# Transposing the next pair's h by VectorE blocks and DMAs instead of TensorE, with x's statistics on ScalarE

### What is the reference?

```python
def block(x, adj, W_lang, W_grav, W_V, W_O, gate_logit, log_sigma, bias):
    h = relu(layernorm(x))
    z_l, z_g, v = h @ W_lang.T, h @ W_grav.T, h @ W_V.T
    zn = z_l / max(norm(z_l), 1e-8)
    A_l = max(zn @ zn.T, 0) * not_eye
    d2 = max(sq(z_g) + sq(z_g).T - 2 * z_g @ z_g.T, 0)
    A_g = exp(-d2 / (2 * exp(log_sigma) ** 2)) * not_eye
    K = s * rownorm(A_l * adj) + (1 - s) * rownorm(A_g * adj)   # s = sigmoid(gate_logit)
    x = x + (K @ v) @ W_O.T
    h = relu(layernorm(x))
    return x + einsum('bnf,nm->bmf', h, adj * adj) + bias
```

### What does the change do?

The 16 TensorE transposes of the next pair's h are taken out of the loop; pair 0 keeps its own. x of the next pair is loaded with its rows dealt to the partitions by quarters of 32, ScalarE writes h over it, VectorE transposes h in 32x32 blocks (four instructions of 128x512), and 16 DMAs of 32 partitions each carry the blocks to the partitions where hT wants them, in 512-byte runs. They write into the buffer that held y's high part, and so wait for the Gram products. ScalarE then halves hT from SBUF, one 128-row quarter at a time, and VectorE forms the low part. The statistics of the next pair's x come from two passes of ScalarE with its accumulator (a sum, then squares of the deviations) and four small GpSimd operations, in place of VectorE's batch-norm instructions. x for the residual is loaded a second time by DMA, in place of a GpSimd copy. The four convolutions stand together at the end of a pair, their finishing additions come after the last split of v, and the splits of hT come before it. Cut to its core:

```diff
+    Q = 32
+    x_quarters = x.rearrange("(p g) (k c j) d -> p (g k) j c d", g=GP, k=NC, j=Q)
...
-        H_TURNED = {0: (gram[0][0], 0), 1: (gram[0][1], 0), 3: (gram[1][0], 1)}
-        PLACES += [place for place in TURNS_AND_OUTPUTS if place[0] != "hT_lo" or place[1] not in H_TURNED]
-
-
-        Y_SPARE = {("yl_lo", 3): (gram[1][1], ("hT_lo", DC, 0, DC)), ("yg_lo", 1): (gram[0][1], ("hT_lo", DC, 0, 2)),
+        PLACES += [("out_ready", j) for j in range(4)]
+
+        Y_SPARE = {("yl_lo", 3): (gram[1][1], ("hT_lo", DC, 0, DC)),
                    ("yg_lo", 3): (gram[1][1], ("yl_lo", DC, 0, DC))}
...
         x_in = [sb(f"x_in{i}", [P, C, D]) for i in range(2)]
+        x_next, blocks = x_in
+        turned_blocks = blocks[:].rearrange("p c d -> p (c d)").rearrange("p (b c j) -> p b c j", c=C, j=Q)
...
-        hT = hi_lo("hT", [P, DC, C * P])
-        y = hi_lo("y", [P, 2, DC, C * P])
+
+        turns = [sb(f"turns{i}", [P, 2, DC, C * P], F32R) for i in range(2)]
+        y_low = sb("y_low", [P, 2, DC, C * P], F32R)
+        hT_of = [[turns[par][:, a] for a in range(2)] for par in range(2)]
+        y_of = [[turns[1 - par][:], y_low[:]] for par in range(2)]
...
+            def load_by_quarters(p):
+                for a in range(C):
+                    sp.dma_start(x_next[a * Q:(a + 1) * Q, :, :], x_quarters[p][a]).then_inc(S[f"ld_x_{a}"], 16)
+
+            def load_rows(p):
+
+                for c in range(C):
+                    after(sp, f"st_out_{c}", 16, p, 16)
+                    sp.dma_start(x1[:, c, :], x_pairs[p][:, c, :]).then_inc(S[f"ld_r_{c}"], 16)
+
+            def move_blocks(p, par):
+
+                after(sp, "turned", C, p - 1, C)
+                after(sp, "mm_q", C, p - 1, C)
+                for a in range(C):
+                    for b in range(C):
+                        sp.dma_start(f(hT_of[par][1])[b * Q:(b + 1) * Q, :, a * P:(a + 1) * P],
+                                     turned_blocks[a * Q:(a + 1) * Q, b::C].rearrange("p m c j -> p m (c j)")
+                                     ).then_inc(S[f"moved_{a}"], 16)
...
+                if first:
+                    sp.wait_ge(S["h_ready"], C)
+                else:
+                    after(sp, "turned", C, p - 1, C)
+                load_by_quarters(p + 1)
+                if not first:
+                    load_rows(p - 1)
+                move_blocks(p + 1, 1 - par)
...
-            def turn_h_chunk(p, j):
-                if j == 0:
-                    after(pe, "h_ready", C, p + 1, C)
-                if j in H_TURNED:
-                    dst, b = flat(H_TURNED[j][0]), H_TURNED[j][1]
-                    after(pe, "kl_mask", GP, p, b + 1)
-                    after(pe, "y_lin", GP, p, b + 1)
-                else:
-                    dst = bank("hT_lo", j, p)
-                for c in range(C):
-                    mm = pe.transpose(dst[:, c * P:(c + 1) * P], h[:, c, j * P:(j + 1) * P], ident[:])
-                mm.then_inc(S["mm_t"], 1)
...
-                for name, j in TURNS_AND_OUTPUTS:
-                    if name == "hT_lo":
-                        turn_h_chunk(p, j)
-                    elif not first:
+                project_v(p, par, (2, 3), first)
+                if not first:
+                    for j in range(C):
                         convolve(p, j, passes)
...
+            def halve(p, par, quarters):
+                for a in quarters:
+                    rows_a = slice(a * P, (a + 1) * P)
+                    after(act, f"moved_{a}", 16 * C, p - 1, 16 * C)
+                    act.activation(hT_of[par][0][:, :, rows_a], f(hT_of[par][1])[:, :, rows_a], ACT.Copy,
+                                   scale=0.5).then_inc(S["hT_hi"], 1)
+
+            def normalise_h(p, cs=range(C)):
                 after(act, "norm0", 1, p, 1)
-                after(act, "mm_t", DC, p - 1, DC)
-                if not (isinstance(p, int) and p < 2):
-                    after(act, "h1_lo", C, p - 2, C)
+                to = h if isinstance(p, int) and p == 0 else x_next
+                for c in cs:
+                    act.activation(to[:, c, :], x_next[:, c, :], ACT.Relu, bias=nm0[:, c:c + 1],
+                                   scale=rs0[:, c:c + 1]).then_inc(S["h_ready"], 1)
+
+            def sum_x_next(p):
+
+                for a in range(C):
+                    after(act, f"ld_x_{a}", 16, p, 16)
+                    after(act, f"moved_{a}", 16 * C, p - 2, 16 * C)
                 for c in range(C):
-                    act.activation(h[:, c, :], x_in[par][:, c, :], ACT.Relu, bias=nm0[:, c:c + 1],
-                                   scale=rs0[:, c:c + 1]).then_inc(S["h_ready"], 1)
+                    act.activation(blocks[:, c, :], x_next[:, c, :], ACT.Copy, accum_out=sum_x[:, c:c + 1]).then_inc(S["x_summed"], 1)
+                after(act, "x_mean", 1, p - 1, 1)
+                for c in range(C):
+                    act.activation(blocks[:, c, :], x_next[:, c, :], ACT.Square, bias=less_mean[:, c:c + 1],
+                                   accum_out=sum_dev[:, c:c + 1]).then_inc(S["dev_summed"], 1)
...
+                    sum_x_next(p + 1)
                     copy_q(p, (0,))
-                    normalise_h1(p - 1)
-                    copy_q(p, (1, 2, 3))
-                normalise_h(p + 1, 1 - par)
+                    normalise_h(p + 1, (0, 1))
+                    copy_q(p, (1,))
+                    normalise_h(p + 1, (2, 3))
+                    normalise_h1(p - 1, (0,))
+                    copy_q(p, (2,))
+                    normalise_h1(p - 1, (1, 2))
+                    copy_q(p, (3,))
+                    normalise_h1(p - 1, (3,))
                 split_hi(p, "mm_v", "v_lo", v[0], "v_hi", (0,))
                 copy_sq_rows(p)
                 clamp_distance(p, 0)
                 clamp_distance(p, 1)
                 split_hi(p, "mm_v", "v_lo", v[0], "v_hi", (1,))
+                halve(p + 1, 1 - par, (0, 1))
                 gauss(p, 0)
                 gauss(p, 1)
-                split_hi(p, "mm_v", "v_lo", v[0], "v_hi", (2, 3))
-                halve(p + 1, "mm_t", lambda j: ring_bank("hT_lo", j))
+                split_hi(p, "mm_v", "v_lo", v[0], "v_hi", (2,))
+                halve(p + 1, 1 - par, (2, 3))
+                split_hi(p, "mm_v", "v_lo", v[0], "v_hi", (3,))
...
+            def twice_rest(p, par, quarters):
+
+                for a in quarters:
+                    rows_a = slice(a * P, (a + 1) * P)
+                    after(dve, "hT_hi", DC, p, a + 1)
+                    dve.scalar_tensor_tensor(out=hT_of[par][1][:, :, rows_a], in0=f(hT_of[par][0])[:, :, rows_a], scalar=-2.0,
+                                             in1=f(hT_of[par][1])[:, :, rows_a], op0=ALU.mult, op1=ALU.add).then_inc(S["hT_lo"], 1)
+
+            def turn_blocks(p):
+                for c in range(C):
+                    after(dve, "h_ready", C, p, c + 1)
+                    dve.transpose(turned_blocks[:, :, c, :], x_next[:, c, :].rearrange("p (b i) -> p b i", i=Q)).then_inc(S["turned"], 1)
...
-                    load_statistics(p + 1, 1 - par, range(C))
                     shift(q, mv1, rs1, nm1, "rstd1", "norm1")
-                    mean_variance(p + 1, st0, mv0, "stat0", "var0")
+                    turn_blocks(p + 1)
                     split_h1(q, (0, 1))
-                    shift(p + 1, mv0, rs0, nm0, "rstd0", "norm0")
-                    split_h1(q, (2, 3))
                 diagonals(p, 0)
                 diagonals(p, 1)
                 mask_cosine(p, 0)
                 mask_cosine(p, 1)
+                if not first:
+                    split_h1(q, (2, 3))
                 split_lo(p, "v_hi", "v_lo", v, "v_lo", (0,))
                 distance(p, 0)
                 distance(p, 1)
                 split_lo(p, "v_hi", "v_lo", v, "v_lo", (1,))
                 sum_cosine(p)
                 factor_l(p)
+                twice_rest(p + 1, 1 - par, (0, 1))
                 split_lo(p, "v_hi", "v_lo", v, "v_lo", (2,))
+                twice_rest(p + 1, 1 - par, (2, 3))
+                split_lo(p, "v_hi", "v_lo", v, "v_lo", (3,))
+                if not first:
+                    finish(q)
...
+            def normals_twice(p):
+                after(pool, "x_summed", C, p - 1, C)
+                standing_alone(pool)
+                pool.tensor_scalar(less_mean[:], sum_x[:], -1.0 / D, None, ALU.mult).then_inc(S["x_mean"], 1)
+                after(pool, "dev_summed", C, p - 1, C)
+                standing_alone(pool)
+                pool.tensor_scalar(ve0[:], sum_dev[:], 0.25 / D, 0.25 * LN_EPS, ALU.mult, ALU.add).then_inc(S["rstd0"], 1)
                 after(pool, "rstd0", 2, p, 1)
                 pool.tensor_tensor(rs0[:], ve0[:], neg_half[:], ALU.pow).then_inc(S["rstd0"], 1)
+                after(pool, "rstd0", 2, p, 2)
+                pool.tensor_tensor(nm0[:], less_mean[:], rs0[:], ALU.mult).then_inc(S["norm0"], 1)
...
-            def move_x(q, par):
```

(160 more changed lines are left out.)

78 lines of the change are left out of this document (31 added, 47 removed).

### Where does the old version spend its time?

The page is one execution under the profiler, slowest core; times in us unless marked ns, Lnnn a source line. Parts: engine busy times, 40 slices in busy tenths (PEclk is TensorE's granted clock), DMA queues, the critical chain, the costliest instruction groups (busy, mean ns, idle before and its releaser), DMA issues.

```text
span 820.8 us, 12650 instructions
## 1 busy us (share of the span) xinstructions
PE 809.4 (99%) x3980; PEld 675.4 (82%) x3980; DVE 605.5 (74%) x1681; ACT 397.5 (48%) x706; POOL 253.4 (31%) x295
## 2 busy tenths in 40 slices
PE   8999999999999999999999999999999999999996
PEld 7888888888888888888888888888888888888884
DVE  4846868777786777777677777767777776777666
ACT  4735364453536445353644535364453536445452
POOL 1001051523315152331614323161432416133433
PEclk9999999999999999999999999999999999999999
DMA  8101003020020203002030200202020020201002
GB/s 282 52 1 52 1 1 103 2 103 0 32 70 0 102 0 102 0 24 78 0 102 0 102 0 13 89 0 102 0 91 12 2 100 0 102 0 51 1 1 104
DMA packets 22323, 38.53 MB, mean 47 GB/s; under 512 B 2464, under 2 KB 4768, under 8 KB 22304
## 3 DMA queue, kind: packets, MB, share of 16 engines
q1 hardware_dynamic: 22016, 37.76, 13.5%
q10 hardware_dynamic: 288, 0.52, 0.2%
HBM read 21.50 MB, written 16.78 MB: 47 GB/s over the span
## 4 chain that ended last, share of the span: by engine, by line
PE 95%; DVE 2%; ACT 1%; issue 0%; DVEq 0%; POOL 0%; POOLq 0%
PE ring L259 38%; PE gram L259 21%; PE ring L335 9%; PE gram L335 5%; PE gram L337 4%; PE ring L337 4%; PE gram L363 3%; PE gram L315 2%; PE rows L371 2%; PE gram L418 2%; PE gram L291 1%; PE ring L315 1%; DVE st L786 1%; PE rows L526 0%; PE ring L280 0%
## 5 line engine op out<-in xcount | busy, mean ns | idle before, releaser
L610 ACT ACTIVATE q_sb<-gram 128x512 f32<-128x512 f32 x64 | 38.0, 594 | 159.0 <-PE gram L259 159.0
L259 PE MATMUL ring<-w_vo_hi,hT_hi 128*128 128x512 f32 x256 | 104.1, 406 | 0.0
L259 PE MATMUL ring<-w_vo_half,hT_lo 128*128 128x512 f32 x256 | 100.4, 392 | 0.0
L259 PE MATMUL ring<-w_vo_lo,hT_hi 128*128 128x512 f32 x256 | 100.3, 392 | 0.0
L259 PE MATMUL gram<-y_hi,hT_hi 128*128 128x512 f32 x256 | 99.7, 389 | 0.0
L259 PE MATMUL gram<-y_hi,hT_lo 128*128 128x512 f32 x256 | 99.7, 389 | 0.0
L259 PE MATMUL gram<-y_lo,hT_hi 128*128 128x512 f32 x256 | 99.6, 389 | 0.0
L567 ACT ACTIVATE y_hi<-ring 128x512 fp32r<-128x512 f32 x86 | 51.3, 598 | 81.9 <-PE ring L337 71.8
L1161 POOL COPY x<-x_in 128x512 f32<-128x512 f32 x60 | 36.7, 614 | 157.2 <-DMA out<-x 156.5
L764 DVE TENSOR_TENSOR y_lo<-ring,y_hi 128x512 fp32r<-128x512 f32 x86 | 58.9, 686 | 34.5 <-ACT y_hi L567 34.3
L1129 POOL TENSOR_SCALAR c_ve<-mv 128x4 f32<-128x4 f32 (+1 forms) x17 | 4.3, 251 | 256.0 <-DVE mv L797 255.9
(11 more groups left out here) (219 smaller groups left out, 1920.5 us busy)
## 6 DMA issues: line engine op xcount, KB each, us to landing
x_in<-in_x SPq DMA_DIRECT2D x64, 256.0 KB, 3.0
out<-x SPq DMA_DIRECT2D x58, 256.0 KB, 2.0
kernels<-in_w_lang_t SPq DMA_DIRECT2D x2, 512.0 KB, 4.8
x<-in_w_grav_t SPq DMA_DIRECT2D x2, 512.0 KB, 6.7
x_in<-in_w_v SPq DMA_DIRECT2D x1, 1024.0 KB, 9.9
q_sb<-in_w_o_t SPq DMA_DIRECT2D x1, 1024.0 KB, 12.0
out<-x_in SPq DMA_DIRECT2D x4, 256.0 KB, 3.6
out<-x ACTq DMA_DIRECT2D x2, 256.0 KB, 3.8
```

Of the source, the lines that this page charges most:

```text
L259: mm = pe.matmul(dst, lhs(a, t), rhs(b, t), start=(t == 0 and (a, b) == passes[0]), stop=(t == terms - 1 and (a, b) == passes[-1]))
L610: act.activation(q_sb[:, c, :], GRAMS[c], ACT.Copy).then_inc(S["q_copied"], 1)
```

### How long did it take before?

| | before |
| --- | --- |
| median of 3 runs | 822.41 us |
| the profiled execution, its own time | 822.51 us |
| its span in the profile | 820.8 us |
| TensorE matmul busy | 809.4 us, 99% of the span |
| VectorE busy | 605.5 us, 74% |
| ScalarE busy | 397.5 us, 48% |
| GpSimd busy | 253.4 us, 31% |
| chain of work that ended last | PE 95%, DVE 2%, ACT 1% |
| DMA bytes | 38.53 MB, mean 47 GB/s |

### What happened to the run time?

Run time stayed within half a per cent, down by 0.26%.

The changed kernel takes 820.22 us, the median of 12 runs (819.42 to 820.87), against 822.31 us of the kernel before on the same chips (821.56 to 822.58). The ratio is 0.9974 with a 95% interval of 0.9966 to 0.9983: faster by a quarter of a per cent, where 803 us were forecast. The profiled execution took 819.7 us, its span is 818.0 us.

A forecast was written before the change was run, and what follows sets the result against it. TensorE was taken to bound the kernel throughout. From 822.4 us, 27 for the transposes came off and 8 of new waiting (6 over the pairs, 2 for the first) went on: about 803 us, range 795 to 824.

The forecast's parts named there:

- TensorE bounds the kernel, and its transposes cost 1.8 us in a pair: TensorE, before the next y: removing the transposes of the next pair's h saves about 1.8 us per pair, about 27 us.
- New waiting of 0.3 to 0.5 us in each pair: Convolutions at a pair's end: TensorE waits for the last split of v, behind four hT splits; 6 us in all.
- The moves take 8 to 10 us and are done in time: DMAs after the Gram products: 1 MB moved by about 456, ahead of the last split of v at 460.33.
- moves of 32 partitions at half the rate: DMA moves, slower case: hT some 4 us late every pair, 60 us against 27, about 855 us; slower overall given 0.21.
- About 2 us once for the first pair: First pair: it has no convolution to hide the moves, so about 2 us of new waiting, once.
- The sum: Whole kernel: 822.4 less 27 for the transposes plus 8 of new waiting, about 803 us.
- ScalarE has room for the two statistics passes: ScalarE during attention and Gram products: eight more passes over 128x512, an estimated 6 us per pair; busy only 48%.
- VectorE's exchange of statistics for block transposes: VectorE in each pair: its statistics give way to four block transposes of like size.

### Why was the prediction wrong?

**The main cause.** The change moved VectorE's last two splits of h1 (a split forms the low part of 128 rows of an operand; h1 is the second layer norm's output, which the convolution takes) to a place where GpSimd adds the bias at the same time. There one of the two takes 1.78 us instead of 0.69, in each of 14 pairs, ahead of the splits of v that the convolutions wait for. With GpSimd's bias additions cut to one column, and VectorE's order left as the change has it, each split took at most 0.69 us and the kernel 804.6 us in one run, against 820.22 us; with the two splits put back ahead of the instructions that take the Gram products' diagonals, where no addition runs beside them, none took more than 0.75 us and the kernel took 805.82 us. 14 pairs at 1.09 us are 15.3 us (all splits of h1 together took 55.4 us, and 40.0 with the additions cut down), most of the 17.2 us by which the forecast of 803 us missed.

**Why two engines at once.** In the kernel after, GpSimd's four additions started at 403.70, while the first of the two splits, begun at 403.42, was under way; the first took 0.68 us, the second 1.78. Both splits read two operands from SBUF, and so does the addition. The splits of v at 405.72 and 409.31, of the same size but with an operand in PSUM, took 0.68 and 0.69 us, the first of them while the additions ran. The Trainium skill, page "SBUF — State Buffer", section "Who interferes with whom", states that a VectorE instruction with two SBUF inputs contends with a GpSimd instruction that reads SBUF, that the contention is an exclusive lock on a shared port pair, and that the order of issue decides which of the two is blocked. The trace agrees: a split alone is 0.69 us, an addition alone about 1.3, and 1.78 us is a split that waits for most of an addition first; the two additions that began while a split was under way took 1.55 and 1.73 us, the other two 1.27 and 1.29. The runs show the overlap and its price; that the port pair is the reason is not shown by a run of its own. The same section of the Trainium skill puts DMAs outside that contention; with 4 of the 16 moves the long split was still 1.78 us, which agrees too.

**TensorE bounds the kernel, and its transposes cost 1.8 us in a pair.** Right. With the additions cut down the kernel came to 17.7 us below the kernel before, with the first pair's loss still in it, and TensorE's span from v to the next y fell from 17.44 us in the kernel before (399.36 to 416.80) to 15.82, where taking out 1.84 us of transposes would give 15.60. In the changed kernel it fell to 16.90 only.

**New waiting of 0.3 to 0.5 us in each pair.** This is the step that failed: it measured 1.30 us, nearly all of it ahead of the second and third convolution. The prediction looked for it in the right place, the last split of v in VectorE's queue, but counted only the four splits of hT that were put ahead of it, and gave no sum for its 0.3 to 0.5 us. It did not speak of the two splits of h1, though the diff moves them too, and so had no term for what they meet at their new place. Without the overlap 0.22 us of waiting is left (15.82 less 15.60), a little under what was forecast. Moving the four splits of hT behind the finishing additions, with the splits of h1 left where the change put them, gave 816.05 us: the waits for the splits of v went, but TensorE then waited for the mixing of the attention kernels, and from the start of y to the attention product it took 13.43 us instead of 12.68.

**The moves take 8 to 10 us and are done in time.** The forecast was short by about 2 us, but in the later pairs the moves are done in time: 16 are issued in 10.4 us and each lands 2.1 us after its issue, about 12 us in all, and a single halving of hT, in the second pair, waited for one (0.47 us). With 4 of the 16 moves TensorE's waits for the splits of v in the loop stayed at 8.5 us. So the strongest way to a slower end, moves of 32 partitions at half the rate, did not happen.

**About 2 us once for the first pair.** Too low. The first pair's next y started 3.9 us later than before and its fourth chunk 5.0 us later, although that pair lost 1.7 us of transposes as well (77.36 to 79.02 in the kernel before), so the new loss there is 6.7 us. The reason given, the moves with no convolution to hide them, is only a part: ScalarE waited 1.92 us for the last of them, with VectorE's last split of v behind the halved hT, but with 4 of the 16 moves TensorE's wait of 3.7 us ahead of y still was 2.5. The rest is VectorE's queue: its block transposes could start only at 65.66, when ScalarE's h came, and the diagonals behind them at 68.41 instead of 64.88; TensorE waited 1.05 us for the diagonals alone. After 4 us nearly idle TensorE then ran 5 us at a granted clock of 0.66, a mean of 1.2 and 2.4 GHz.

**The sum.** Against the forecast of 803 us, the long split adds 15.3 us, the first pair 4.7 us (6.7 less 2), and the rest of the waiting was 3 us (14 at 0.22) instead of 6. That is 17.0 us of the 17.2 by which the forecast was too low; the 0.22 us is read from one pair.

**ScalarE has room for the two statistics passes.** Right: ScalarE went from 397.5 to 473.8 us busy, 5.1 us in each of 15 pairs where 6 were forecast. Its copies of the Gram products still waited for TensorE (57.8 us in all, 159.0 before), and TensorE waited for them once, 0.5 us, as in the kernel before. VectorE's exchange of statistics for block transposes cost nothing either: its busy time went from 605.5 to 606.2 us, although its splits of h1 grew by about 14 us (41.7 to 55.4).

### What carries over to other kernels?

When an operation is moved in an engine's queue, look up what the other engines do at the new time, and price it by what it meets there: here a VectorE operation with both inputs in SBUF took 1.78 us beside a GpSimd operation that reads SBUF, and 0.69 us alone. When a large piece of work leaves the bounding engine, every queue that feeds it has that much less time, so count the whole chain ahead of each wait (here diagonals, masks, splits, distances, clamps, splits of v), and not only what the diff adds at its end. The least, median and greatest duration of one operation over all pairs (681, 693, 1782 ns) show an overlap that a mean hides.

### What did the runs show that was not expected?

GpSimd pays as well where the two meet. In the kernel after, four of its multiply-adds over 128x512 that write h took 3.04 us in all and the median was 775 ns; in the kernel before, where VectorE's splits of h1 ran in between them, the median was 1,301 ns. That the splits are the reason there was not tried. The four bias additions took 5.74 us in the kernel after and 5.05 us when the splits of h1 were back in front of the diagonals.

The idle stretch of TensorE in the first pair cost more than its length: after 0.29 us of work between 79 and 83 us the granted clock was 0.66 from 83 to 88, and the first three chunks of y took 5.81 us (82.91 to 88.72), against 4.68 us in the kernel before (79.02 to 83.70).
